# Attention in chunks of 512 queries over all heads, with projections as jobs between its steps and the values product in halves of 64 keys

### Which function is being tuned?

```python
mod = (_silu(L0_c) @ L0_wmod).reshape(L0_c.shape[0], 6, 1, -1)
sa, ca, ga, sb, cb, gb = (mod[:, 0], mod[:, 1], ...)
...
h = _layernorm(x, axis=-1) * (1 + ca) + sa
x = x + ga * _L0_attn_ref(h, W_K, W_Q, W_V, W_O)     # 16 heads of 64, causal
h = _layernorm(x, axis=-1) * (1 + cb) + sb
x = x + gb * _L0_ffn_ref(h, ...)   # top-1 of 8 experts, and a shared expert
```

### Which lines change?

Attention is turned over: the outer loop goes over the chunks of 512 queries, the next over the 8 pairs of heads. `pairs` holds K and V of all pairs, `Qb` the queries of one chunk, `hT` one chunk of normalized tokens. Everything else up to the second norm's logits becomes a job: "T" (transposes, the modulation by sa and ca applied on the way out of PSUM), "K", "Q", "V" (8 matmuls of 512 columns each), "O" (half an output tile, 8 matmuls), "H" (transposes of the second norm), "L" (logits). A table says after which step of attention each job runs; the first 12 jobs run ahead of attention, and the output jobs of the last four tiles behind it, between the first blocks of the shared expert. Blocks of W_Q and W_K are loaded once for each chunk, 32 loads in place of 8, into three buffers. A step's values product becomes four matmuls of 64 keys: two ahead of a later step's scores, two behind them. The values lag two steps behind the exponentials (one before), and six buffers hold the exponentials (four before). The experts stay as they were, but for their first blocks.

```diff
-STEPS = [(fc, qc, pc) for fc in range(FC) for qc in range(NTC)
+STEPS = [(qc, fc, pc) for qc in range(NTC) for fc in range(FC)
          for pc in range(4 * qc + 4)]
...
+FRONT = turns(0) + qk(0, (0, 1)) + vs(0, range(4))
+BY_GROUP = {
+    (0, 0): qk(0, (2, 3)) + vs(0, range(4, 8)) + qk(0, (4,)),
+    (0, 1): qk(0, (5, 6, 7)) + turns(1),
...
+    (3, 1): outs((1, 2)) + outs((3,))[:1],
+    (3, 2): outs((3,))[1:] + [("H", 0)] + outs((4,)) + [("H", 1)],
...
+LAST = outs((12, 13, 14, 15)) + [("H", t) for t in range(12, 16)] + [("L", 3)]
...
+                def quarter(i, h, r):
...
+                    k = slice(64 * r, 64 * r + 64)
+                    first = (i % 2) ^ h ^ r == 0
+                    return e.matmul(
+                        z2[:, 512 * h + c:512 * h + 512],
+                        pairs[k, o:o + 128],
+                        PT[i % NPT][k, 512 * h + c:512 * h + 512],
...
                 def values(i):
...
-                    e.matmul(z2[:, c:512], Vb[:, o:o + 128],
-                             PT[i % 4][:, c:512], start=(pc == 0), stop=last,
-                             skip_group_check=True)
...
+                    quarter(i, i % 2, 0)
+                    quarter(i, 1 - i % 2, 1).then_inc(p_half, 1)
+
+                def other_quarters(i):
+                    e.wait_ge(p_half, i + 1)
+                    quarter(i, 1 - i % 2, 0)
+                    quarter(i, i % 2, 1).then_inc(p_pv, 1)
...
+                for job in FRONT:
+                    job_of(job)
+                scores(0)
+                scores(1)
+                for i in range(NST + LAG):
+                    v = i - LAG
+                    if v >= 0:
+                        values(v)
+                    if i + 2 < NST:
+                        scores(i + 2)
+                    if v >= 0:
+                        other_quarters(v)
+                        for job in AFTER.get(v, ()):
+                            job_of(job)
+
+                gate_up("s", 0, 0)
+                gate_up("s", 0, 1)
+                for t in range(12, NB):
+                    project_o(t, 0)
+                    project_o(t, 1)
+                for k in range(4):
+                    turn_h2(12 + k)
+                    gate_up("s", 0, 2 + k)
```

More of the change, by code:

```diff
@@ L39, with first_step, last_step, qk @@
 NRING = 8
-NXT = 7
-NSHA = 8
-CAST0 = (E8 - 1) * NUN
-CAST_AT = [(fc, p) for fc in range(FC - 3, FC) for p in (6, 18, 30)]
-assert NB - 1 + len(CAST_AT) == NUN
+NXT = 3
+NWQ = 3
+def first_step(qc, fc):
+    return STEPS.index((qc, fc, 0))
+def last_step(g):
+    return first_step(g // FC, g % FC) + 4 * (g // FC) + 3
+def qk(c, fcs):
+    return [(kind, c, fc) for fc in fcs for kind in "KQ"]
+def vs(c, ks):
+    return [("V", 4 * c + k % 4, k // 4) for k in ks]
+def turns(c):
+    return [("T", c, m) for m in range(4)]
@@ new lines, in by_act, with kept @@
+def by_act(job):
+    return job[0] == "V" or (job[0] == "T" and job[2] % 2 == 0)
+def kept(n):
+    return sum(1 for j in FJOBS[:n + 1] if by_act(j) == by_act(FJOBS[n]))
+MOD_AT, STAT_AT, NORM_AT, WO_AT = {}, {}, {}, {}
+for _n in range(16, 26):
+    _k = _n - 16
+    MOD_AT[first_step(0, 2) + (_k * 22) // 10] = _n
+for _n in range(26, 40):
+    MOD_AT[first_step(1, (_n - 26) // 2) + 2 + 4 * (_n % 2)] = _n
+for _n in range(40, 48):
+    MOD_AT[first_step(2, _n - 40) + 2] = _n
+for _t, _v in ((7, first_step(0, 0) + 2), (8, first_step(0, 3)),
+               (9, first_step(0, 4)), (10, first_step(0, 5)),
+               (11, first_step(0, 6)), (12, first_step(1, 2)),
+               (13, first_step(1, 3)), (14, first_step(1, 4)),
+               (15, first_step(1, 5))):
+    STAT_AT[_v + 1] = _t
@@ new lines @@
+for _t, _v in ((4, first_step(0, 0)), (5, first_step(0, 0) + 1),
+               (6, first_step(0, 0) + 3), (7, first_step(0, 1) + 1),
+               (8, first_step(0, 4) + 2), (9, first_step(0, 5) + 2),
+               (10, first_step(0, 6) + 2), (11, first_step(0, 7) + 2),
+               (12, first_step(1, 3)), (13, first_step(1, 4)),
+               (14, first_step(1, 5)), (15, first_step(1, 6))):
+    NORM_AT[_v] = _t
+for _n in range(8):
+    WO_AT[first_step(2, 4 + _n // 2) + 4 + 4 * (_n % 2)] = _n
@@ new lines @@
+STAT2_AT = {STEP_OF["O", t, 1] + 1: t for t in range(12)}
+ROW_AT = {v + 1: t for v, t in STAT2_AT.items()}
+SPREAD_AT = {v + 5: t for v, t in STAT_AT.items()}
+SPREAD_AT.update({v + 5: NB + t for v, t in STAT2_AT.items()})
+OVER_AT = {last_step(g) + 6: g for g in range(NG - 1)}
+SCALE_AT = {last_step(g) + (4 if g < FC else 5): g for g in range(NG - 1)}
+PLUS_AT = {v + 5: t for v, t in STAT2_AT.items()}
+QK_AT = {}
+for _n in range(2, FC * NTC - NWQ):
+    _v = min(STEP_OF["Q", _n // FC, _n % FC] + 5,
+             STEP_OF["K", (_n + NWQ) // FC, (_n + NWQ) % FC] + 2)
+    QK_AT.setdefault(_v, []).append(_n + NWQ)
@@ new lines @@
+CAST0 = (E8 - 1) * NUN
+CAST_AT = {first_step(q, f) + 4 * q - 1: 8 * (q - 1) + f
+           for q in range(1, NTC) for f in range(FC)}
+assert len(CAST_AT) == NUN
+SH_AT = {STEP_OF["O", 3, 1] + 6: (0, 1), STEP_OF["O", 7, 1] + 6: (2, 3),
+         STEP_OF["O", 11, 1] + 6: (4, 5), first_step(3, 6) + 6: (6, 7, 8),
+         first_step(3, 6) + 10: (9, 10), first_step(3, 7) + 6: (11, 12)}
+assert len(MOD_AT) == 32 and len(STAT_AT) == 9 and len(NORM_AT) == 12
+assert len(WO_AT) == 8 and len(SPREAD_AT) == 21 and len(OVER_AT) == NG - 1
@@ L52, in diag_of @@
+assert len(SCALE_AT) == NG - 1 and len(PLUS_AT) == 12 and len(SH_AT) == 6
 def diag_of(i):
-    return sum(1 for (_f, qc, pc) in STEPS[:i] if pc >= 4 * qc)
+    return sum(1 for (qc, _f, pc) in STEPS[:i] if pc >= 4 * qc)
 SLICES = [(0, 4)] + [(4 + 2 * s, 2) for s in range(6)]
@@ L146, in build_nc @@
[L146 to L155, removed]
@@ L195, in build_nc, with at @@
[L195 to L201, removed]
+    RC = BASE + 200 * KB
+    def at(name, shape, dtype, kb):
+        return nc.alloc_sbuf_tensor_at(name, shape, dtype,
+                                       offset=BASE + int(kb * KB))
@@ new lines, in build_nc @@
+    pairs = at("pairs", [128, FC * BW], BF16, 0)
+    zs = at("zs", [128, 3 * FC * CH], BF16, 80)
+    Qb = at("Qb", [128, FC * CH], BF16, 104)
+    hT = at("hT", [128, DC * CH], BF16, 112)
+    wqk = [at(f"wqk{i}", [128, 2 * DC * 128], BF16, o)
+           for i, o in enumerate((120, 124, 180))]
+    wv = at("wv", [128, DC * D], BF16, 128)
+    wo = at("wo_s", [128, FC * D], BF16, 128)
+    PT = [at(f"PT{i}", [128, 1024], BF16, 144 + 2 * i) for i in range(NPT)]
+    stA = [at(f"stA{i}", [128, 512], F32, 156 + 2 * i) for i in range(2)]
@@ new lines, in build_nc @@
+    stB = [at(f"stB{i}", [128, 512], F32, 160 + 2 * i) for i in range(2)]
+    rec = [at(f"rec{i}", [128, 512], F32, 164 + 2 * i) for i in range(2)]
+    xt = [at(f"xt{i}", [128, D], F32, 168 + 4 * i) for i in range(NXT)]
+    hb = [at(f"hb{i}", [128, D], BF16, 184 + 2 * i) for i in range(TPC)]
+    wf = [at(f"wf{i}", [128, D], F32, 4 * i) for i in range(8)]
+    wm = [at(f"wm{i}", [128, D], F32, o) for i, o in enumerate((96, 100, 192))]
+    c_bc = at("c_bc", [128, D], F32, 196)
+    ga_bc = at("ga_bc", [128, D], F32, 168)
@@ new lines, in build_nc @@
+    wos = [at(f"wos{i}", [128, D], F32, 172 + 4 * i) for i in range(2)]
+    xw = [at(f"xw{i}", [128, D], F32, 168 + 4 * i) for i in range(4)]
+    xn = [at(f"xn{i}", [128, D], F32, 184 + 4 * i) for i in range(2)]
+    h2tm = [at(f"h2tm{i}", [128, D], BF16, 192 + 2 * i) for i in range(NH2)]
+    sb_bc = at("sb_bc", [128, D], F32, 120)
+    cb_bc = at("cb_bc", [128, D], F32, 124)
+    Hc = [at(f"Hc{i}", [128, DC * CH], BF16, o)
+          for i, o in enumerate((0, 12, 20, 32))]
+    XgT = at("XgT", [128, DC * CAP], BF16, 0)
@@ L202, in build_nc @@
+    ring = [at(f"ring{i}", [128, UNIT], BF16, o) for i, o in enumerate(
+        (104, 108, 112, 116, 120, 124, 184, 188))]
+    act = at("act", [128, 20 * 512], BF16, 144)
+    gx_bc = at("gx_bc", [128, D], F32, 164)
+    shw_at = ([80 + 4 * i for i in range(6)] + [40 + 4 * i for i in range(10)]
+              + [128 + 4 * i for i in range(4)]
+              + [168 + 4 * i for i in range(4)])
     shw = [at(f"shw{i}", [128, UNIT], BF16, o) for i, o in enumerate(shw_at)]
@@ L251, in build_nc @@
         ld_wm = [sem(f"ld_wm{i}") for i in range(3)]
+        ld_wo = [sem(f"ld_wo{i}") for i in range(2)]
         d_row = sem("d_row")
@@ L256, in build_nc @@
         ld_wv = sem("ld_wv")
-        ld_qk = [sem(f"ld_qk{i}") for i in range(2)]
+        ld_qk = [sem(f"ld_qk{i}") for i in range(NWQ)]
         ld_xw = [sem(f"ld_xw{i}") for i in range(4)]
@@ L421, in _ @@
-                e.wait_ge(p_s, NST)
-                for t in range(2, 4):
-                    e.dma_start(xw[t][:], x_h.ap()[t * 128:(t + 1) * 128, :]
-                                ).then_inc(ld_xw[t], 16)
+                load_x(7)
+                for n in range(16, 19):
+                    load_wm(n)
+                for t in range(8, 11):
+                    load_x(t)
```

(233 more changed lines are left out.)

969 lines of the change are left out of this document (419 added, 550 removed).

### Where does the old version spend its time?

One profiled execution on the slowest core, in us unless ns is written; L12 is line 12 of the kernel. 1 busy time (PEld: TensorE's weight loads), 2 busy tenths in 40 slices (PEclk: granted clock), 3 DMA queues, 4 the chain that ended last, 5 costly groups with the idle time before them and its releaser, 6 DMA issues.

```text
span 1517.0 us, 23741 instructions; the slowest of 8 cores (1497.8 to 1517.0 us)
## 1 busy us (share of the span) xinstructions
PE 1373.9 (91%) x8001; PEld 719.2 (47%) x8080; DVE 585.9 (39%) x974; ACT 539.6 (36%) x799; POOL 389.1 (26%) x540
## 2 busy tenths in 40 slices
PE   3297999999999789689989899999999999999996
PEld 2143333333333234334547548657567576576463
DVE  6455365666533369313222223232232232232222
ACT  0264677878788746310211111202202111111010
POOL 2254121222221236640212121230221121211221
PEclk9998999999999999789999999999999999999998
DMA  8998234343232479798878967977978978789683
GB/s 266 247 142 113 72 91 129 109 128 98 56 60 55 96 200 313 171 153 187 152 147 185 145 163 170 166 165 164 177 175 168 184 171 144 175 172 150 147 290 100
DMA packets 67426, 235.08 MB, mean 155 GB/s; under 512 B 12000, under 2 KB 12016, under 8 KB 66928
## 3 DMA queue, kind: packets, MB, share of 16 engines
q0 software_dynamic: 43088, 155.25, 55.0%
q1 hardware_dynamic: 19616, 65.73, 13.1%
q10 hardware_dynamic: 4608, 12.58, 2.5%
HBM read 327.88 MB, written 46.19 MB: 247 GB/s over the span
## 4 chain that ended last, share of the span: by engine, by line
PE 75%; DMA 12%; ACT 4%; issue 3%; DVE 2%; POOL 1%; another core or an unknown queue 1%; SPq 0%; ACTq 0%; DVEq 0%; POOLq 0%
PE S L698 35%; PE z L745 9%; PE ut L745 8%; PE ut L506 7%; PE S L565 6%; PE z L589 5%; PE z L594 3%; DMA wf<-wmod 3%; DMA xt<-x 3%; ACT PT L884 3%; DMA xw<-x 2%; PE S L524 2%; DMA y<-XR,il_s 1%; DMA ring<-wrt 1%
## 5 line engine op out<-in xcount | busy, mean ns | idle before, releaser
L698 PE MATMUL S<-XgT,ring 128*128 128x384 bf16 x2048 | 337.6, 328 | 6.5 <-DVE act L1225 4.2
L930 ACT ACTIVATE sil<-S 128x384 f32<-128x384 f32 (+2 forms) x240 | 109.3, 455 | 635.5 <-PE S L698 618.5
L1225 DVE TENSOR_TENSOR act<-sil,S 128x384 bf16<-128x384 f32 (+2 forms) x240 | 122.2, 510 | 425.5 <-PE S L698 409.0
L698 PEld LDWEIGHTS S<-XgT,ring 128*128 128x128 bf16 x2048 | 201.3, 98 | 141.1 <-issue 10.8
L698 PE MATMUL S<-Hb,shw 128*128 128x256 bf16 (+1 forms) x1792 | 230.0, 291 | 7.3 <-DVE act L1225 7.2
L884 ACT ACTIVATE PT<-S 128x1024 bf16<-128x1024 f32 x224 | 212.9, 1030 | 42.0 <-PE S L565 41.5
L698 PEld LDWEIGHTS S<-Hb,shw 128*128 128x128 bf16 x1792 | 175.9, 98 | 61.2 <-issue 15.7
L315 POOL DMA_DIRECT2D ring<-wrt x168 | 89.8, 537 | 395.8 <-PE S L698 341.3
L1340 POOL TENSOR_SCALAR_AFFINE_SELECT PT<-PT 128x256 bf16<-128x256 bf16 x128 | 69.6, 552 | 253.7 <-ACT PT L884 202.4
L565 PE MATMUL S<-Qb,Kb 64*128 64x512 bf16 (+3 forms) x640 | 115.7, 355 | 14.2 <-ACT PT L884 11.5
L506 PE MATMUL ut<-Hb,wqk 128*128 128x512 bf16 x489 | 116.6, 379 | 2.3 <-DMA wqk<-wqk 0.9
(11 more groups left out here) (111 smaller groups left out, 1298.8 us busy)
## 6 DMA issues: line engine op xcount, KB each, us to landing
ring<-wrt POOLq DMA_DIRECT2D x168, 512.0 KB, 12.3
wm<-wmod SPq DMA_DIRECT2D x32, 512.0 KB, 4.6
wbf<-wrt POOLq DMA_DIRECT2D x24, 512.0 KB, 10.0
shw<-wsh POOLq DMA_DIRECT2D x24, 512.0 KB, 12.6
ring<-wbf POOLq DMA_DIRECT2D x24, 512.0 KB, 6.1
wf<-wmod SPq DMA_DIRECT2D x16, 512.0 KB, 12.2
xt<-x ACTq DMA_DIRECT2D x16, 512.0 KB, 26.0
xw<-x SPq DMA_DIRECT2D x16, 512.0 KB, 6.0
```

What stands on the lines that cost most here:

```text
L698: mm = e.matmul(out, w[:, m * 1024 + dc * 128: m * 1024 + (dc + 1) * 128], rhs, start=(dc == 0), stop=(dc == DC - 1), skip_group_check=True)
L930: e.activation(sil[q % 2][:, 0:n], S2[q % 2][:, 0:n], AF.Silu).then_inc(a_sl, 1)
L1225: e.tensor_mul(act[:, a0 + ic * n:a0 + (ic + 1) * n], sil[q % 2][:, 0:n], S2[q % 2][:, 512:512 + n]).then_inc(v_act, 1)
```

### What were the times without the change?

| what | value |
|---|---|
| time, median of 3 runs | 1526.79 us (1520.95 to 1590.61) |
| profiled execution, span of the slowest core | 1517.0 us (cores 1497.8 to 1517.0) |
| PE busy over the span | 1373.9 us, 91% |
| ScalarE (ACT), VectorE (DVE), GpSimd (POOL) busy | 36%, 39%, 26% |
| chain that ended last | PE 75%, DMA 12%, ACT 4% |
| 304 to 380 us (attention): PE / ACT / DVE busy of 76 | 73.60 / 60.47 / 50.05 us |
| 76 to 152 us (norms and values): PE busy of 76 | 64.67 us |
| 494 to 646 us (end of attention, output, second norm): PE busy of 152 | 123.87 us |
| 1000 to 1400 us (routed experts): PE busy of 400 | 399.26 us |

### What happened to the run time?

The edit cost 2.8% of the run time.

The change made the kernel slower: 1567.18 us against 1523.87 us for the kernel before on the same chip, a ratio of 1.028 with a 95% interval of 1.0245 to 1.0318. The forecast was 1420 us. Times are medians of all executions; ratios and their intervals leave out disturbed executions, such as one of 1763 us here.

A forecast was written before the change was run, and what follows sets the result against it. TensorE was taken to bound attention: start near 80 us, 430 us of its work and 15 to 25 us of uneven filling put the experts near 535 us against 641, saving about 105 us: 1420 us, range 1375 to 1465.

The forecast's parts named there:

- 83 us for the changes between 64-row and 128-row matmuls: Attention's steps: values in 64-row pairs avoid 0.26 us of row-shape changes a step, 320 x 0.26 = 83 us of TensorE time.
- The wait of the second pair for the first: Attention's steps: the wait between the two halves takes back part of the 83 us; no size given.
- attention as the larger of two sums: From attention's start to the experts: TensorE's work 430 us, ScalarE's about 350 us, which binds only in the last chunk.
- uneven filling: Jobs between attention's steps: 15 to 25 us added to TensorE's 430 us, so experts' work begins near 535 us.
- The front: Ahead of attention: the front still needs its 16 wmod blocks, so attention starts near 80 us.
- The other side: Attention's values: quarter matmuls don't run side by side, costing 115 us, time near 1535 us; slower by over 2% 0.03.

### Why was the prediction wrong?

**The main cause.** The work that the change moves into attention is paid there almost in full, beside steps that got no shorter, and TensorE waits longer on top of it. From the kernel before to the one after, attention grew by 171 us. Adding up, from the trace, the time from each matmul to the next (at most to its own modelled end), jobs held TensorE for 228 us in place of 99, steps for 248 in place of 250, and it was idle for 66 in place of 22. The stretches ahead of attention and behind it, which the moved work left, shrank by 133 us. So the 129 us of added jobs used up nearly all that the move gave, and the 44 us of added idle time are about the whole of the 44 us by which the span grew. The waits that grew are those for the exponentials, from 13.4 to 29.0 us, and for the accumulator's second half, from 1.6 to 21.3 us.

How little of a job is hidden shows in two ways. With 28 value projections and 24 half output tiles doing their matmuls twice, 90 us of TensorE work added 88 us to the time. And where a job lies between two full-width exponentials, these start 2.49 us apart (median), 1.57 us more than without a job, for a job of about 1.85 us. In the kernel before it was 1.26 us for a job of 1.73. ScalarE has two buffers of scores in hand, 1.8 us of exponentials counted from the scores that fill the second; the rest of the step goes off that, and the next scores come only behind the job. So ScalarE runs dry (1.45 us behind one job in the timeline), and the next steps are again paced by its exponentials, 0.92 us each, so that the lost time isn't made up.

**The step that failed first: 83 us for the changes between 64-row and 128-row matmuls.** The prediction held that TensorE bounds attention before. It took a step's 0.92 us for TensorE's own time, three slots of 0.22 us plus 0.26 us of changes, and let the steps fall to 0.55 us on average, 176 us in all. In a stretch without jobs, the 0.92 us are ScalarE's: six full-width exponentials took 5.61 us before and 5.58 us after, and with 192 of the changed kernel's exponentials cut to half their width its steps without a job went every 0.76 us. By the sum above, steps held TensorE for 250 us before and 248 us after, 72 us over the forecast. With whole values put back in the changed kernel the time was 1568.3 against 1567.2 us. With the quarters put into the kernel before it was 1.8% slower (0.7 to 2.8%), not 83 us faster. The changes are real but smaller in effect: where TensorE is late, a step takes 0.86 us with whole values and 0.75 with quarters. The wait of the second pair for the first takes back 0.10 us of the step, which the prediction had named without a size, and a change is paid behind each job.

**The second: attention as the larger of two sums.** TensorE's work was put at 430 us, ScalarE's at 350 us, and only 15 to 25 us were added for uneven filling. The total of the jobs was right, in part by luck: 230 us forecast with the transposes (124 jobs at 1.73 us, where 112 at about 1.85 us run in attention and 8 behind it), 228 us by the same sum over the trace. So was ScalarE's, busy 356 us. But attention took 542 us: 248 of steps, 228 of jobs and 66 of TensorE idle (22 before). Here two engines that hand each other every step through two buffers did not run at the larger of their sums. They alternate between the pace of one and the pace of the other: with 71 us taken off the exponentials the time fell by 18 to 23 us, and with 78 us of jobs taken out by 34 us, while TensorE's idle time in attention rose from 66 to 100 us. The page Perfetto Trace Analysis of the Trainium skill says, under Optimization Strategy, that regimes with different most-contended engines may gain from being interleaved; here that interleaving ended 2.8% slower. It also says there that the same gap repeating on the engine that should be saturated can mean that there isn't room for the next tile's buffer. ScalarE's gaps behind jobs (1.28, 1.45 and 2.37 us in the stretch read) look like that, but no run here changed the number of score buffers.

**The front.** Attention was to start at 80 us and started at 100 us. The blocks of wmod were not the only thing ahead: VectorE's statistics of the x tiles stood between its blocks, and the chain shows it waiting 5 to 12 us for one tile after another. VectorE came to the end of the last of these blocks at 70.9 us, 13 us later than the 57.9 us of the kernel before. The other 7 us of the miss fit one VectorE operation on 128x8 numbers right behind it, which took 6.96 us while GpSimd cleared a tile for 6.92 us; the same operation took 0.17 us later in the run. No run moved that clearing. Of the 140 us between forecast and measurement, 20 lie ahead of attention, 87 in it (542 us against about 455) and 33 behind it, 14 of these in the 64 matmuls of the last output jobs.

**The other side.** The way to slower that the prediction named, quarters that don't run side by side, did not happen: their pairs start together, two in 0.39 us. The chance of 0.03 given to slower left out that the moved work could cost as much inside attention as outside.

**What stays open.** Shortening 52 jobs from eight matmuls to one gave 34 us back where 65 to 85 were expected. TensorE waited 34 us more in that run, and its steps took 16 us more at a granted clock of 0.91 in place of 0.97; no run separates the clock from the waits. Why the quarters made the kernel before slower is shown for 10 of 16 us of its attention, as longer waits for the causal select and the accumulator. With whole values, the scores placed ahead of them and the accumulator's two halves waited for one by one, the changed kernel gained 8 us where 10 to 25 were expected, though the waits for the accumulator fell from 21 to about 10 us in all: other waits took their place.

### What carries over to other kernels?

Before moving work into a stage because an engine has idle time there, read how long that engine can leave its partner alone: here two buffers of scores, 1.8 us less the rest of the step, against jobs of 1.85 us, of which 1.57 us were paid. Price a cost per step from the interval at which the slower partner starts (0.90 us for ScalarE), not from the gaps on the faster one. A run that doubles the suspected work tells at once whether more of it would be hidden, and here left the clock nearly alone (0.96 against 0.97) where taking work away did not (0.91). It prices the added work only; what the work that was there costs has to be read from the intervals.

### What did the hardware show that was not expected?

TensorE's granted clock fell in the middle of attention, to the lower of its two levels, which had not happened in the first 320 us of attention before. In the kernel after:

```profile
416.00:419.30 3.30, 1.15 (x10) 0.73 (x12) 1.27 (x2) 3.18 (x5) 0.52 (x1) 1.00 1.53 288
419.30:422.80 3.50, 3.50 (x15) 1.03 (x11) 1.33 (x2) 2.09 (x3) 0.81 (x2) 0.51 0.20 22
422.80:426.00 3.20, 3.06 (x24) 1.32 (x23) 1.82 (x2) 1.05 (x3) 1.03 (x2) 1.00 0.39 150
```

TensorE had waited, busy 1.15 of 3.30 us, while ScalarE was busy 3.18; then it was granted half, 1.2 GHz, for 3.5 us in which it was busy throughout, and the full 2.4 GHz again behind that. The job in that stretch took 2.78 us in place of 1.85. So the wait for ScalarE was followed by a slower job, 0.93 us more. Over attention the clock was 0.97 (0.99 before), and 0.91 with 52 jobs cut to one matmul each.

A clearing by GpSimd and a small VectorE operation beside it ended together: 6.96 us for 128x8 numbers, where the same operation took 0.17 us at 306 us. All 8 cores show the 6.96 us. In the kernel before, VectorE's block of wmod beside the same kind of clearing (7.01 us) took 7.58 us in place of 1.22.

A wait of TensorE for its own earlier matmul cost as much here as a change of shape: between scores and the second pair of quarters, which wait for the first, the starts stand 318 ns apart (median), where whole values behind scores stand 322 ns apart and one full-width matmul behind another 216 ns.
